# Last projection of a transformer kernel: loads in another order, the second group turned earlier, three buffers

### What does this kernel compute?

```python
src = layernorm(x)                               # 1024 tokens x 256 per core
q = rope(src @ Wq)                               # 16 heads of 16
k = rope(src @ Wk_c @ Wk)
v = src @ Wv_c @ Wv
# rope: x1 = x[..., ::2], x2 = x[..., 1::2]; [x1*cos - x2*sin, x1*sin + x2*cos]
attn = softmax(q @ k.T / sqrt(16)) @ v           # the next stage, reads q, k, v from DRAM
```

### What was edited?

The arrays are loaded in the order x, wq, down, up, ident, second x, cos, sin, each waited for by its own semaphore, where one semaphore counted six of them. TensorE's list becomes turn 0, pair 0, turn 1, pair 1, pair 2, and then all values; ScalarE copies the second group's turned tokens ahead of every part; VectorE normalizes the second group before its first multiplication and splits its turned tokens between pairs 0 and 1. `prod` and `parts` have three buffers in place of two. GpSimd subtracts for pairs 0 and 1, VectorE for pair 2. The stores keep their number and size; the values of the first group are still stored ahead of pair 2, and the normalized second group is now stored ahead of pair 0.

```diff
@@ -695,6 +695,9 @@
...
     pairs = [(g, kind) for g in range(groups) for kind in range(2) if kind == 1 or (g * G) % T < query_tokens]
+    NP = len(pairs)
+    assert groups == 2 and NP == 3
+    KINDS = (0, 1, 2)
     with Phase(nc, tag + "_fp") as ph:
...
-        prod = sb("prod", [P, 2, 4, G])
-        parts = sb("parts", [P, 2, 2, 3, G], BF16)
+        prod = sb("prod", [P, NP, 4, G])
+        parts = sb("parts", [P, NP, 2, 3, G], BF16)
...
-        weights_in, x_in = sem("weights_in"), [sem("x_in0"), sem("x_in1")]
+        joins_in, ident_in, wq_in, tables_in = sem("joins_in"), sem("ident_in"), sem("wq_in"), sem("tables_in")
+        x_in = [sem("x_in0"), sem("x_in1")]
...
+        last_rest_ready, last_lo_ready = sem("last_rest_ready"), sem("last_lo_ready")
         val_out = [sem("val_out0"), sem("val_out1")]
-        parts_out = [sem("parts_out0"), sem("parts_out1")]
-        NW = 6
+        parts_out = sem("parts_out")
...
             load_x(0)
-            for dst, a in ((ident, w["ident"]), (down, w["ffn_down"]), (up, w["ffn_up"]),
-                           (wq_raw, w["wq"].rearrange("(h p) f -> p h f", p=P)), (cos, w["cos"]), (sin, w["sin"])):
-                sp.dma_start(dst[:], a).then_inc(weights_in, 16)
+            for dst, a, s in ((wq_raw, w["wq"].rearrange("(h p) f -> p h f", p=P), wq_in), (down, w["ffn_down"], joins_in),
+                              (up, w["ffn_up"], joins_in), (ident, w["ident"], ident_in)):
+                sp.dma_start(dst[:], a).then_inc(s, 16)
             load_x(1)
+            for dst, a in ((cos, w["cos"]), (sin, w["sin"])):
+                sp.dma_start(dst[:], a).then_inc(tables_in, 16)
...
-                        sp.wait_ge(ready, 2 * m + odd + 1)
-                        sp.dma_start(dst, parts[:, m % 2, odd, part]).then_inc(parts_out[m % 2], 16)
-
-            m = 0
+                        if part == 2 and m == NP - 1:
+                            sp.wait_ge(last_lo_ready, odd + 1)
+                        else:
+                            sp.wait_ge(ready, 2 * m + odd + 1)
+                        sp.dma_start(dst, parts[:, m, odd, part]).then_inc(parts_out, 16)
+
+            def store_values(g):
+                sp.wait_ge(v_ready, 2 * g + 2)
+                sp.dma_start(group_view(v_d, g), val[:, g % 2]).then_inc(val_out[g % 2], 16)
+
             for g in range(groups):
                 sp.wait_ge(ln_chain, (g + 1) * LN_LINKS)
                 sp.dma_start(group_view(src_d, g), src[:, g % 2]).then_inc(src_out[g % 2], 16)
-                while m < len(pairs) and pairs[m][0] == g:
-                    store_parts(m)
-                    m += 1
-                    if pairs[m - 1][1] == 0 and g + 2 < groups:
-                        load_x(g + 2)
-                sp.wait_ge(v_ready, 2 * g + 2)
-                sp.dma_start(group_view(v_d, g), val[:, g % 2]).then_inc(val_out[g % 2], 16)
+            store_parts(0)
+            store_parts(1)
+            store_values(0)
+            store_parts(2)
+            store_values(1)
             for i in range(2):
-                sp.wait_ge(src_out[i], groups // 2 * 16)
-                sp.wait_ge(val_out[i], groups // 2 * 16)
-                sp.wait_ge(parts_out[i], (len(pairs) + 1 - i) // 2 * 96)
+                sp.wait_ge(src_out[i], 16)
+                sp.wait_ge(val_out[i], 16)
+            sp.wait_ge(parts_out, NP * 96)
...
@@ -784,24 +790,18 @@
...
-                    nc.gpsimd.tensor_tensor(prod[:, m % 2, 2 * odd + 1], prod[:, m % 2, 2 * odd], parts[:, m % 2, odd, 0],
+                    nc.gpsimd.tensor_tensor(prod[:, m, 2 * odd + 1], prod[:, m, 2 * odd], parts[:, m, odd, 0],
                                             ALU.subtract).then_inc(rest_ready, 1)
-                if m >= 2:
-                    pool.wait_ge(parts_out[m % 2], m // 2 * 96)
                 for odd in range(2):
                     pool.wait_ge(rest_ready, 2 * m + odd + 1)
                     pool.wait_ge(mid_ready, 2 * m + odd + 1)
-                    nc.gpsimd.tensor_tensor(parts[:, m % 2, odd, 2], prod[:, m % 2, 2 * odd + 1], parts[:, m % 2, odd, 1],
+                    nc.gpsimd.tensor_tensor(parts[:, m, odd, 2], prod[:, m, 2 * odd + 1], parts[:, m, odd, 1],
                                             ALU.subtract).then_inc(lo_ready, 1)
             power(0)
-            m = 0
-            for g in range(groups):
-                if g + 1 < groups:
-                    power(g + 1)
-                while m < len(pairs) and pairs[m][0] == g:
-                    low(m)
-                    m += 1
+            power(1)
+            for m in range(NP - 1):
+                low(m)
...
+                if m == 0:
+                    dve.wait_ge(tables_in, 2 * 16)
                 dve.wait_ge(pair_made, m + 1)
-                if m >= 2:
-                    dve.wait_ge(hi_ready, 2 * (m - 1))
-                    dve.wait_ge(lo_ready, 2 * (m - 1))
...
-                    nc.vector.tensor_tensor(prod[:, m % 2, n], tile, table[:, t], ALU.mult).then_inc(multiplied, 1)
+                    nc.vector.tensor_tensor(prod[:, m, n], tile, table[:, t], ALU.mult).then_inc(multiplied, 1)
...
-                    nc.vector.tensor_tensor(prod[:, m % 2, 2 * odd], prod[:, m % 2, 2 * odd], prod[:, m % 2, 2 * odd + 1],
+                    nc.vector.tensor_tensor(prod[:, m, 2 * odd], prod[:, m, 2 * odd], prod[:, m, 2 * odd + 1],
                                             (ALU.subtract, ALU.add)[odd]).then_inc(rot_ready, 1)
+            def split_weight(kind):
+
+                dve.wait_ge(w_hi_ready, kind + 1)
+                raw = wq_raw[:, :, :] if kind == 0 else pair_ps[kind - 1][:, :, 0:C]
+                nc.vector.tensor_tensor(w_lo[:, kind], raw, w_hi[:, kind].bitcast(F32), ALU.subtract).then_inc(w_lo_ready, 1)
+
+            def low(m):
+
+                for odd in range(2):
+                    dve.wait_ge(rot_ready, 2 * m + odd + 1)
+                    dve.wait_ge(hi_ready, 2 * m + odd + 1)
+                    nc.vector.tensor_tensor(prod[:, m, 2 * odd + 1], prod[:, m, 2 * odd], parts[:, m, odd, 0],
+                                            ALU.subtract).then_inc(last_rest_ready, 1)
+                for odd in range(2):
+                    dve.wait_ge(last_rest_ready, odd + 1)
+                    dve.wait_ge(mid_ready, 2 * m + odd + 1)
+                    nc.vector.tensor_tensor(parts[:, m, odd, 2], prod[:, m, 2 * odd + 1], parts[:, m, odd, 1],
+                                            ALU.subtract).then_inc(last_lo_ready, 1)
+
             norm(0)
-            dve.wait_ge(weights_in, NW * 16)
-            for kind, raw in ((1, pair_ps[0]), (2, pair_ps[1]), (0, wq_raw)):
-
-                dve.wait_ge(w_hi_ready, (1, 2, 0).index(kind) + 1)
-                raw = wq_raw[:, :, :] if kind == 0 else raw[:, :, 0:C]
-                nc.vector.tensor_tensor(w_lo[:, kind], raw, w_hi[:, kind].bitcast(F32), ALU.subtract).then_inc(w_lo_ready, 1)
+            for kind in KINDS:
+                split_weight(kind)
             split_source(0)
-            m = 0
-            for g in range(groups):
-                if g + 1 < groups:
-                    norm(g + 1)
-                while m < len(pairs) and pairs[m][0] == g:
-                    multiply(m)
-                    m += 1
-                if g + 1 < groups:
-                    split_source(g + 1)
+            norm(1)
+            multiply(0)
+            split_source(1)
+            multiply(1)
+            multiply(2)
+            low(2)
...
                 act.wait_ge(turned, g + 1)
-                if g >= 2:
-                    act.wait_ge(v_made, 2 * (g - 1))
...
             def highs(m):
-                if m >= 2:
-                    act.wait_ge(parts_out[m % 2], m // 2 * 96)
                 for odd in range(2):
                     act.wait_ge(rot_ready, 2 * m + odd + 1)
-                    nc.scalar.copy(parts[:, m % 2, odd, 0], prod[:, m % 2, 2 * odd]).then_inc(hi_ready, 1)
+                    nc.scalar.copy(parts[:, m, odd, 0], prod[:, m, 2 * odd]).then_inc(hi_ready, 1)
+
+            def mids(m):
                 for odd in range(2):
-                    act.wait_ge(rest_ready, 2 * m + odd + 1)
-                    nc.scalar.copy(parts[:, m % 2, odd, 1], prod[:, m % 2, 2 * odd + 1]).then_inc(mid_ready, 1)
+                    if m == NP - 1:
+                        act.wait_ge(last_rest_ready, odd + 1)
+                    else:
+                        act.wait_ge(rest_ready, 2 * m + odd + 1)
+                    nc.scalar.copy(parts[:, m, odd, 1], prod[:, m, 2 * odd + 1]).then_inc(mid_ready, 1)
             def values(g, r):
                 act.wait_ge(v_made, 2 * g + r + 1)
...
-            act.wait_ge(joined, 2)
-            for kind in (1, 2, 0):
+            for kind in KINDS:
                 if kind == 0:
-                    act.wait_ge(weights_in, NW * 16)
+                    act.wait_ge(wq_in, 16)
+                else:
```

(70 more changed lines are left out.)

### Where does the old version spend its time?

The page is one execution under the profiler, slowest core; times in us unless marked ns, Lnnn a source line. Parts: engine busy times, 40 slices in busy tenths (PEclk is TensorE's granted clock), DMA queues, the critical chain, the costliest instruction groups (busy, mean ns, idle before and its releaser), DMA issues. The chain is left out here.

```text
span 2311.7 us, 33920 instructions; the slowest of 8 cores (2297.0 to 2311.7 us)
## 1 busy us (share of the span) xinstructions
PE 1953.2 (84%) x12162; PEld 1216.6 (53%) x12162; DVE 1532.1 (66%) x3214; ACT 1019.0 (44%) x1526; POOL 817.1 (35%) x952
## 2 busy tenths in 40 slices
PE   5899838999999999996738999999759998537868
PEld 5788712333233233223627888898657777412256
DVE  5897638999999999991753544454347776436533
ACT  3454524778777777774522212222132221106720
POOL 3356864233222122100451424243354441255310
PEclk9999956999999999997868999999879999658979
DMA  4024552222211111104431100100040000233110
GB/s 123 1 65 123 171 138 86 61 69 74 70 42 56 53 42 56 34 2 120 154 127 46 38 26 28 35 24 26 15 140 21 18 18 12 87 115 99 51 45 9
DMA packets 116731, 145.62 MB, mean 63 GB/s; under 512 B 22516, under 2 KB 91380, under 8 KB 115926
## 3 DMA queue, kind: packets, MB, share of 16 engines
q1 hardware_dynamic: 92982, 106.66, 15.0%
q0 software_dynamic: 23584, 36.80, 5.5%
HBM read 94.02 MB, written 49.03 MB: 62 GB/s over the span
## 5 line engine op out<-in xcount | busy, mean ns | idle before, releaser
L1249 DVE TENSOR_REDUCE f_fa_pm<-f_fa_ring 128x1 f32<-128x512 f32 x1152 | 718.3, 684 | 83.7 <-PE f_fa_ring L1318 79.0
L1208 ACT ACTIVATE f_fa_probs<-f_fa_score 128x1024 f32<-128x1024 f32 x576 | 561.9, 1022 | 215.9 <-PE f_fa_score L1343 213.1
L1318 PE MATMUL f_fa_ring<-f_fa_ks,f_fa_qs 64*128 64x512 bf16 x1152 | 304.6, 401 | 66.1 <-DMA f_fa_qs<-ffn_qk 55.5
L1343 PE MATMUL f_fa_score<-f_fa_qs,f_fa_ks 64*128 64x512 bf16 (+1 forms) x2304 | 319.0, 383 | 28.9 <-issue 15.1
L1357 PE MATMUL f_fa_acc<-f_fa_probs,f_fa_va 128*32 128x512 f32 (+1 forms) x2560 | 316.8, 567 | 2.2 <-ACT f_fa_probs L1208 1.1
L1318 PEld LDWEIGHTS f_fa_ring<-f_fa_ks,f_fa_qs 64*128 64x128 bf16 x1152 | 85.1, 94 | 389.4 <-DVE f_fa_pm L1249 260.6
L1343 PEld LDWEIGHTS f_fa_score<-f_fa_qs,f_fa_ks 64*128 64x128 bf16 (+1 forms) x2304 | 112.8, 96 | 141.9 <-issue 39.8
L1896 POOL TENSOR_TENSOR fe_hl<-fe_v,fe_hh 128x384 fp32r<-128x384 f32 x88 | 88.8, 1016 | 102.5 <-ACT fe_hh L1935 102.3
L1977 DVE SCALAR_TENSOR_TENSOR fe_acc<-fe_ex,fe_row,fe_acc 128x256 f32<-128x256 f32 x132 | 63.9, 484 | 87.1 <-PE fe_ex L2052 84.0
L1149 POOL COPY f_fa_va<-f_fa_values 128x256 f32<-128x256 f32 x40 | 15.8, 395 | 298.6 <-PE f_fa_acc L1357 273.7
L2742 POOL TENSOR_TENSOR ra_prod<-ra_q 128x1024 f32<-128x1024 f32 x32 | 72.6, 2270 | 101.9 <-ACT ra_q L2783 101.3
(11 more groups left out here) (450 smaller groups left out, 4441.8 us busy)
## 6 DMA issues: line engine op xcount, KB each, us to landing
ffn_qk<-fr_parts SPq DMA_DIRECT2D x96, 128.0 KB, 2.3
f_fa_ks<-ffn_qk SPq DMA_DIRECT2D x80, 128.0 KB
f_fa_raw<-w POOLq DMA_DIRECT2D x20, 512.0 KB, 6.1
fe_row<-sorted_rows SPq DMA_DIRECT2D x11, 780.0 KB, 4.4
f_fa_qs<-ffn_qk SPq DMA_DIRECT2D x128, 64.0 KB
f_fa_ks<-ffn_qk POOLq DMA_DIRECT2D x160, 32.0 KB, 3.1
f_fa_values<-ffn_values SPq DMA_DIRECT2D x5, 1024.0 KB, 12.2
fr_x<-x SPq DMA_DIRECT2D x8, 512.0 KB, 9.6
```

The source lines that it names most:

```text
L1208: nc.scalar.activation(probs[n % 4][:, :, :], score[n % 2][:, :, :], ACT.Exp, scale=SCALE).then_inc(exp_done, 1)
L1249: nc.vector.tensor_reduce(pm[:, j % 2, j // 4, j // 2 % 2:j // 2 % 2 + 1], bank(x)[:, :], AX.X, ALU.max).then_inc(ring_read, 1)
L1318: nc.tensor.matmul(bank(x)[:, :], qs[u % NB][rows, 0, p * P:(p + 1) * P], ks[u % NB][rows, 0, half * G:(half + 1) * G], start=True, stop=T ...
L1343: mm = nc.tensor.matmul(score[n % 2][:, h], ks[u % NB][rows, part, k * P:(k + 1) * P], qs[u % NB][rows, part, queries], start=part == 0, s ...
```

### How fast was the old version?

| what | value |
|---|---|
| median of 3 runs | 2314.8 us |
| profiled execution, its own time | 2313.44 us |
| its span on the slowest core (core 6) | 2311.7 us |
| spans of the 8 cores | 2297.0 to 2311.7 us |
| mean granted TensorE clock of the cores | 0.908 to 0.915 |
| first load issue of the changed stage | 1983.83 us |
| last store issue of the changed stage | 2035.93 us |
| first load issue of the next stage | 2040.26 us |

### Did it help?

Change in run time: -0.47%.

The changed kernel takes 2307.66 us (median of 10 runs), the kernel before, run beside it, 2317.88 us. The ratio is 0.9953 with a 95% interval of 0.9936 to 0.9971: about 10.9 us less (6.7 to 14.8), faster, and within 1%. Ratios leave out executions in which the cores of one die ran at a lower clock and took longer. The profiled execution took 2305.79 us, its longest core (core 0) 2304.0 us.

A forecast was written before the change was run, and what follows sets the result against it. Bound by a chain through every engine and waits in it: some 3 us from loads plus 10.4 us from VectorE's run make 13.4, less 1.5 for slow adds and crowded stores, a gain of 12: 2303.0 us, from 2296 to 2311.

The forecast's parts named there:

- The loads: Start of the stage: TensorE's joins need three fewer loads in front, so pair 0 starts some 3 us earlier.
- VectorE's run: VectorE from pair 0's end to the last rotation: no gaps, 13.2 us where it took 23.6, 10.4 us less.
- pair 2: Last term of VectorE's gapless run, after multiplications, splitting and pair 1: 3.8 us.
- The slow adds beside GpSimd: VectorE's adds while GpSimd subtracts: they can take 1634 ns where 687 was usual.
- the sum without any allowance: Earlier start of some 3 us plus VectorE's 10.4 us: 13.4 us won by the last rotation.
- The 1.5 us taken off: Deduction from the 13.4 us for crowded stores and for VectorE's adds slowed beside GpSimd, both together.
- Behind the last rotation: End of the stage: little won; SyncE's last issue moves from 2035.93 to about 2022.5 us at best.
- a queue without pauses: SyncE's stores: about 0.6 us for each of twenty, now issued without a pause.
- VectorE's faster split of the last pair: Splitting pair 2: about 0.7 us an operation on VectorE, where GpSimd took 1.15.
- The rival of a lower clock: Attention and experts behind the stage: 1.5% less clock costs 4 us; with jammed stores 2317 us; no separate chance given.

### Why the prediction came out nearly right, and where its sum was off

The forecast was 2303.0 us, 12 less than before; 10.9 us (6.7 to 14.8) were measured, and 10.5 us in the stage. **The main cause of the gain is the order of the engines' lists**: the second group's tokens were turned early but copied by ScalarE only after all part work of the first two pairs, and both TensorE and VectorE stood still for it. The new order put alone into the old kernel made the stage 7.4 us shorter (56.74 to 49.35). The second cause is the loads: with their old order and single semaphore put back, the stage took 3.75 us more (46.20 to 49.95). No run parts the two; but the arrays that the joins read are the third and fourth load in both orders, which points to their own semaphore as what lets the joins start early. The third buffer and VectorE's split of the last pair brought nothing that can be seen on top of the new order (49.35 without them, 49.95 with them, both with the old loads). The other way round, with the old order and everything else new, the stage was 6.6 us longer than with the whole change.

**The loads.** The prediction had the first pair start some 3 us earlier, since the joins needed three fewer loads in front. VectorE's first multiplication came 3.0 us earlier (23.66 to 20.63 us after the first load). Right.

**VectorE's run.** It was to fall from 23.6 us to 13.2 us, from the first pair's end to the last rotation's. It fell from 23.54 to 14.79 us: no gaps, as said, but 1.6 us longer. The term that was mis-sized is pair 2: 3.8 us in the sum, 5.44 us on core 0 (2013.09 to 2018.53). The slow adds beside GpSimd had been put into pair 1 alone, where they stood before the change; they came in both. The timeline on core 0 shows pair 1's and pair 2's adds (two each) at 2.30 and 3.05 us, where pair 0's, with GpSimd at rest, took 1.28. Without the wait in front, pair 2's adds now meet GpSimd's subtractions for pair 1:

```profile
2006.14 1.28 DVE L832 TENSOR_TENSOR f_fp_prod<-f_fp_prod 128x512 f32<-128x512 f32 x2
...
2010.86 2.30 DVE L832 TENSOR_TENSOR f_fp_prod<-f_fp_prod 128x512 f32<-128x512 f32 x2
...
2015.26 2.72 POOL L798 TENSOR_TENSOR f_fp_parts<-f_fp_prod,f_fp_parts 128x512 bf16<-128x512 f32 x2
...
2015.48 3.05 DVE L832 TENSOR_TENSOR f_fp_prod<-f_fp_prod 128x512 f32<-128x512 f32 x2
```

So at the last rotation 11.6 us were won (47.01 to 35.42), where the sum without any allowance had 13.4. The 1.5 us taken off were meant for such adds and for the crowded stores together; the adds alone used them up.

**Behind the last rotation.** The prediction said that little is won there, as SyncE must issue twenty stores one after another without a pause, and that the last issue moves 13.4 us forward at best. In fact 1.3 us were lost: the last issue starts 10.3 us earlier (52.34 to 42.09 us after the first load). The step that missed this is the reading of what ends last, which named only the part stores and a queue without pauses. The values of both groups had been moved behind all pairs, and ScalarE copies the first ones only behind the last pair's high parts. So SyncE's queue stood still twice, on core 0 from 2018.53 to 2020.18 us for the first values (1.66 us, the same on all cores), with ready parts of pair 2 behind them in the list, and from 2024.68 to 2025.47 us for the second ones:

```profile
2007.50 11.03 SPq L759 DMA_DIRECT2D ffn_qk<-f_fp_parts  x12
2020.18 0.36 SPq L763 DMA_DIRECT2D ffn_values<-f_fp_val  x1
2020.59 4.09 SPq L759 DMA_DIRECT2D ffn_qk<-f_fp_parts  x6
2025.47 0.37 SPq L763 DMA_DIRECT2D ffn_values<-f_fp_val  x1
```

TensorE can't write the second values before ScalarE has copied the first ones: it idled 5.19 us and made most of them at half the clock, and their store, no longer a part store, was the stage's last to become ready. With ScalarE's copy of the first values moved ahead of those high parts, both pauses went, the idle time fell to 1.96 us and the stage to 45.21 us; there SyncE's queue was the limit that the prediction had named. On the other side, the prediction counted VectorE's faster split of the last pair here. With the third buffer it is worth 1.3 us in the old order (from the last rotation to the last issue 4.00 us, and 5.33 in the kernel before), and nothing that can be seen in the new one.

That the total still came within 1.1 us of the forecast is in part luck: one allowance stood for two effects and covered the first, the loss at the end was not in the sum, and 0.3 us came back between the last issue and the stage's end and 0.6 us behind the stage.

**What stands behind the stage.** The rival of a lower clock there did not come: from the stage's end to the end of the span it was 273.2 us before and 272.5 us after, at a mean granted clock of 0.82 both times.

### What carries over to other kernels?

When a transposed tile is ready long before the engine that copies it gets to it, look at that engine's list before adding buffers: 7.4 of 10.5 us came from order alone, with two buffers as before. When the first matmuls need only two small arrays, let them wait for a semaphore of these arrays, and not for one that counts all loads (3.75 us here, together with the order of the loads, which left these two in their place). And when work is moved behind the critical one to make room, follow it to the end: the values, off the path before, set the end after. An in-order store queue that meets a store that isn't ready holds back the ready ones behind it. A stage's length on all cores resolves what the total can't, and one core can mislead: at the same idle time TensorE's clock fell on six cores and stayed on two.

### What did the runs show of the hardware?

**VectorE and GpSimd hold each other up.** In the changed kernel an add of two 128x512 float32 tiles in SBUF took VectorE 0.68 us alone and up to 1.65 us while GpSimd subtracted, and GpSimd's subtractions went from 1.16 to as much as 1.63 us. VectorE's multiplications of a PSUM tile by a table stayed between 0.67 and 0.69 us throughout. By the Trainium skill (SBUF — State Buffer, "SBUF: two separate sides") an operation of VectorE with two SBUF inputs and one of GpSimd that reads SBUF take a shared pair of ports as an exclusive lock, and "the other fully blocks"; the trace agrees in which operations are lengthened and which are not, and in the order of their ends: an add of pair 2 that started at 2016.89 us, beside a subtraction that ended at 2017.98, ended at 2018.53.

**TensorE's clock followed the gaps, but not by their length alone.** In the windows of the changed kernel's core 0, the first pair ran at a granted clock of 0.50 (1.2 GHz), pair 1 and, after a gap of 1.30 us, pair 2 at 1.00 (2.4 GHz), and the second values, after 5.19 us of idling, at 0.50 again:

```profile
1998.10:2003.40 5.30, 5.26 (x13) 4.04 (x14) 3.12 (x14) 0.00 (x0) 1.01 (x1) 0.50 0.00 1
2004.30:2007.30 3.00, 3.00 (x15) 2.19 (x13) 3.00 (x6) 1.47 (x2) 0.00 (x0) 1.00 0.20 69
2008.70:2011.60 2.90, 2.90 (x13) 2.39 (x14) 2.90 (x6) 1.24 (x2) 2.90 (x4) 1.00 0.53 138
```

```profile
2019.80:2024.00 4.20, 4.20 (x20) 4.20 (x21) 1.47 (x3) 1.98 (x4) 0.00 (x0) 0.50 0.69 215
```

Columns: window, its length, busy us (count) of PE, PEld, DVE, ACT and POOL, granted clock, DMA share, GB/s. Pair 2's twelve matmuls took 3.0 us, where they took 5.5 us at 0.50 before the change (core 6, after 7.88 us of idling). With the first values copied earlier the idle was 1.96 us. On core 0 the second values then ran at 1.00, on core 1 the clock fell soon after their start and their mean was 0.64:

```profile
2018.20:2021.00 2.80, 2.80 (x24) 2.80 (x24) 2.65 (x4) 1.78 (x4) 1.44 (x1) 1.00 0.41 110
```

```profile
2014.20:2018.90 4.70, 4.63 (x24) 4.42 (x24) 4.40 (x6) 3.42 (x7) 1.52 (x1) 0.64 0.62 191
```

Core 4 was like core 0, and five more cores like core 1, all with 1.96 to 1.99 us of idling. By the Trainium skill (TensorE: Matmul & The Clock Gate, "Loop structure matters more than you think") a long wait between matmuls is what lets the clock drop. The longest waits agree on all eight cores: after 5.19 to 5.24 us in the changed kernel the second values ran at 0.50 from within 0.05 us of their start, and after gaps of 1.30 to 1.44 us pair 2 ran at 1.00. The wait of 1.96 us shows that a shorter one can cost the clock too; why it did so on six cores and not on two is left open.

**Issuing a store has a price.** A part store of 128 KB kept SyncE's queue busy for 0.6 us in the median of the changed kernel (1.18 us at most) and landed 2.3 us after issue in the median before the change and 2.5 us after it. Six of them and the two values' stores of 512 KB, in a row, took 5.5 us of one queue (2020.22 to 2025.76 us with the first values copied earlier), whatever the engines in front had gained.
